# Three streams of expert tiles change from the first to the second half of the inner columns at turns 10, 13 and 16 instead of all at turn 13

**Profiler page.** The page is one execution under the profiler, slowest core; times in us unless marked ns, Lnnn a source line. Parts: engine busy times, 40 slices in busy tenths (PEclk is TensorE's granted clock), DMA queues, the critical chain, the costliest instruction groups (busy, mean ns, idle before and its releaser), DMA issues.

```text
span 2980.4 us, 42253 instructions; the slowest of 8 cores (2891.4 to 2980.4 us)
## 1 busy us (share of the span) xinstructions
PE 2487.8 (83%) x14242; PEld 1172.6 (39%) x14242; DVE 1130.8 (38%) x1794; ACT 948.9 (32%) x1371; POOL 955.2 (32%) x1176
## 2 busy tenths in 40 slices
PE   5668999888867888889838887888777988979997
PEld 2333444444433333344413343444433344434443
DVE  4324775961111211112202232323545466566333
ACT  2433111767755222232311222222523033041210
POOL 2221120111121555556624564652212221221211
PEclk9889999999988999999968999999889999989999
DMA  8543999779996556928699889495789998998874
GB/s 194 176 128 86 155 136 177 148 119 163 157 164 170 117 162 143 218 61 189 152 194 219 214 186 245 103 256 194 246 199 224 215 207 231 156 242 172 161 173 98
DMA packets 236976, 517.90 MB, mean 174 GB/s; under 512 B 80608, under 2 KB 93152, under 8 KB 227680
## 3 DMA queue, kind: packets, MB, share of 16 engines
q0 software_dynamic: 152256, 292.31, 55.6%
q1 hardware_dynamic: 84512, 222.90, 23.0%
HBM read 1232.04 MB, written 141.62 MB: 461 GB/s over the span
## 4 chain that ended last, share of the span: by engine, by line
PE 53%; DMA 14%; another core or an unknown queue 10%; issue 8%; ACT 6%; DVE 5%; POOL 3%; SPq 1%; ACTq 0%; DVEq 0%; POOLq 0%
PE pb L1764 7%; PE pb L1741 6%; DMA wu<-eut,idxh 5%; PE pb L1459 5%; PE pb L1758 4%; PE pb L1468 4%; PE pb L807 4%; PE pb L813 4%; PE pb L1484 4%; PE pb L1205 3%; ACT eT L1264 3%; PE pb L1221 2%; DMA y<-d_y,slot 2%; PE pb L849 2%
## 5 line engine op out<-in xcount | busy, mean ns | idle before, releaser
L1345 POOL DMA_INDIRECT wg<-egt,idxg x312 | 309.0, 990 | 352.4 <-PE pb L1468 142.5
L1459 PE MATMUL pb<-wg,xT 128*128 128x512 bf16 x1248 | 315.4, 392 | 98.3 <-DMA wg<-egt,idxg 61.5
L1559 DVE SCALAR_TENSOR_TENSOR eth<-eth,pb 128x512 f32<-128x512 f32 x156 | 106.9, 685 | 652.2 <-ACT eth L1523 613.0
L1264 ACT ACTIVATE eT<-pb,c_neg 128x1024 bf16<-128x1024 f32 (+1 forms) x320 | 300.3, 983 | 155.2 <-PE pb L1205 121.1
L1468 PE MATMUL pb<-wu,xT 128*128 128x512 bf16 x1248 | 314.8, 394 | 33.8 <-DMA wu<-eut,idxh 17.2
L1484 PE MATMUL pb<-wdn,hT 128*128 128x512 bf16 x1248 | 285.5, 382 | 46.1 <-DVE h L1565 39.5
L2161 POOL DMA_DIRECT2D ring<-l1w x280 | 150.6, 541 | 465.9 <-PE pb L1758 145.5
L1741 PE MATMUL pb<-cxn,ring 128*128 128x512 bf16 x1024 | 244.9, 399 | 65.1 <-ACT h L1886 64.3
L1764 PE MATMUL pb<-ring,h 128*128 128x512 bf16 x1024 | 222.9, 379 | 4.3 <-DMA ring<-l1w 4.1
L1459 PEld LDWEIGHTS pb<-wg,xT 128*128 128x128 bf16 x1248 | 116.4, 100 | 232.9 <-issue 133.4
L1468 PEld LDWEIGHTS pb<-wu,xT 128*128 128x128 bf16 x1248 | 123.9, 100 | 200.6 <-issue 68.8
(11 more groups left out here) (214 smaller groups left out, 3193.2 us busy)
## 6 DMA issues: line engine op xcount, KB each, us to landing
ring<-l1w POOLq DMA_DIRECT2D x280, 256.0 KB, 7.1
d_y<-yb SPq DMA_DIRECT2D x78, 512.0 KB
d_dt<-edt POOLq DMA_DIRECT2D x128, 256.0 KB
yp<-d_y SPq DMA_DIRECT2D x39, 512.0 KB
ring<-d_wl SPq DMA_DIRECT2D x72, 256.0 KB, 3.4
xf<-x SPq DMA_DIRECT2D x32, 512.0 KB, 7.8
wgu<-sgu POOLq DMA_DIRECT2D x16, 512.0 KB
d_sh<-ysb SPq DMA_DIRECT2D x32, 256.0 KB
```

The costliest lines, as they stand in the source:

```text
L1264: a.activation(t.eT[p % 2][:, 0:n], score_bank(t, p)[:, 0:n], AF.Exp, bias=t.neg10[:], scale=SCALE).then_inc(s["s_ex"], 1)
L1345: g.indirect_dma_start(out=t.wg[st][:, c, :, :].rearrange("p a b -> p (a b)"), out_offset=None, in_=aps["egt"], in_offset=ix(ap=t.idxg[:, ...
L1459: last = te.matmul(t.pb[b][:], t.xT[v % 2][:, kc, :], t.wg[st][:, 2 * sub + kc // 4, kc % 4, :], start=(kc == 0), stop=(kc == 7))
```

**Old kernel.**

| | before |
|---|---|
| time, median of 3 | 3003.68 us (2982.61 to 3133.96) |
| profiled execution | 2981.99 us |
| span of its slowest core (core 1) | 2980.4 us |
| spans of cores 0 to 7 | 2961.4, 2980.4, 2891.4, 2970.0, 2916.5, 2946.7, 2924.0, 2932.0 us |
| PE, DVE, ACT, POOL busy | 83%, 38%, 32%, 32% of the span |
| DMA | 517.90 MB, mean 174 GB/s |
| queue of the GpSimd loads | 292.31 MB, 55.6% of the 16 engines' span |

**Computes.**

```python
logits = xt @ gate_w.T
_, idx = jax.lax.top_k(logits + beta, K)                      # K = 2
probs = jax.nn.sigmoid(jnp.take_along_axis(logits, idx, axis=-1))
c = jnp.zeros((B, E), xt.dtype).at[jnp.arange(B)[:, None], idx].add(probs)
g = jnp.einsum('bh,ehm->bem', xt, gate_proj_w)
u = jnp.einsum('bh,ehm->bem', xt, up_proj_w)
h = jax.nn.silu(g) * u
eo = jnp.einsum('bem,emh->beh', h, down_proj_w)
combined = jnp.einsum('beh,be->bh', eo, c)
```

**Patch.** A table `LO`/`HI` now gives the tiles of each stream for each half. First half: stream 0 has tiles 0 to 9 (10 turns), stream 1 has 22 down to 10 (13 turns), stream 2 has 23 to 38 (16 turns). Second half: 0 to 15 (16 turns), 28 down to 16 (13 turns), 29 to 38 (10 turns). Each stream still has 26 turns. Since the cuts between streams differ per half, the index tables `idxg`, `idxu` and `idxh` exist once per half; a few small vectors of layer 1 move to another place in SBUF to make room. `y_done`, the add of `yp` and its loads ask `visit` for the half instead of comparing with `NJ`.

```diff
@@ alloc_all
+    l1c0 = cn.pos - 512
...
-    t.idxg = sb(nc, cn, "idxg", [128, NJ], I32)
-    t.idxu = sb(nc, cn, "idxu", [128, NJ], I32)
+    t.idxg = [sb(nc, cn, f"idxg{i}", [128, NJ], I32) for i in range(2)]
+    t.idxu = [sb(nc, cn, f"idxu{i}", [128, NJ], I32) for i in range(2)]
...
-    t.idxh = nc.alloc_sbuf_tensor_at("idxh", [128, NJ], I32, offset=lat0)
+    t.idxh = [nc.alloc_sbuf_tensor_at("idxh0", [128, NJ], I32, offset=lat0),
+              sb(nc, cn, "idxh1", [128, NJ], I32)]
@@ router
-    v.memset(t.eq[:, 0:1], 0.0)
-    v.tensor_tensor(t.eq[:, 1:13], t.ej[:, 1:13], t.ej[:, 0:12], ALU.is_equal)
-    v.tensor_tensor(t.eq[:, 13:26], t.ej[:, 13:26], t.ej[:, 14:27], ALU.is_equal)
-    n = own(v.tensor_tensor(t.eq[:, 26:NJ], t.ej[:, 26:NJ], t.ej[:, 25:NJ - 1], ALU.is_equal))
...
+    for hf in range(2):
+        n = own(v.memset(t.eq[:], 0.0))
+        yield "step"
+        for st in range(3):
+            a, b = LO[hf][st], HI[hf][st]
+            if st == 1:
+                e = v.tensor_tensor(t.eq[:, a:b - 1], t.ej[:, a:b - 1], t.ej[:, a + 1:b],
+                                    ALU.is_equal)
+            else:
+                e = v.tensor_tensor(t.eq[:, a + 1:b], t.ej[:, a + 1:b], t.ej[:, a:b - 1],
+                                    ALU.is_equal)
+        n = own(e)
+        yield "step"
+        n = own(v.tensor_scalar(t.eq[:], t.eq[:], BIG, t.rc[:, 102:103], ALU.mult, ALU.add))
+        yield "step"
+        for d, rows in ((t.idxg, 1024.0), (t.idxu, 128.0), (t.idxh, 512.0)):
+            n = own(v.scalar_tensor_tensor(t.ix[:], t.ej[:], rows, t.eq[:], ALU.mult, ALU.add))
+            yield "step"
+            e = v.tensor_copy(d[hf][:], t.ix[:])
...
@@ order of the visits
+LO = [[0, 10, 23], [0, 16, 29]]
+HI = [[10, 23, 39], [16, 29, 39]]
+
 def visit(v):
-    hf, r, st = v // NJ, (v % NJ) // 3, v % 3
-    return hf, st, 25 - r if st == 1 else 13 * st + r
+    r, st = v // 3, v % 3
+    n0 = HI[0][st] - LO[0][st]
+    hf = int(r >= n0)
+    q = r - n0 * hf
+    return hf, st, HI[hf][st] - 1 - q if st == 1 else LO[hf][st] + q
+
+def count(v, hf):
+    return sum(visit(w)[0] == hf for w in range(v))
@@ pool_w (idxh and idxu likewise)
-                                 in_=aps["egt"], in_offset=ix(ap=t.idxg[:, j:j + 1], axis=0),
+                                 in_=aps["egt"], in_offset=ix(ap=t.idxg[hf][:, j:j + 1], axis=0),
@@ pool_exp
-        if w == NJ:
+        if w == 3 * HI[0][0]:
             wait_cv(g, s, 32)
@@ y_done
-    if v < NJ:
-        e.wait_ge(s["s_y"], v + 1)
-    else:
-        e.wait_ge(s["v_y"], v - NJ + 1)
+    hf = visit(v)[0]
+    e.wait_ge(s["v_y" if hf else "s_y"], count(v + 1, hf))
@@ act_exp
-        if 0 < v <= NJ:
+        if v > 0 and visit(v - 1)[0] == 0:
             y(v - 1)
@@ dve_exp
-        if w > NJ:
+        if w > 0 and visit(w - 1)[0] == 1:
             y(w - 1)
@@ sp_exp
     def yload(v):
-        j = visit(v)[2]
-        if v < NJ + 2:
-            sp.wait_ge(s["s_y"], v - NJ + 1)
-        else:
-            sp.wait_ge(s["v_y"], v - NJ - 1)
-        u = v - NJ
+        j, m = visit(v)[2], count(v, 1)
+        u = first[j]
+        assert u < v - 2
+        if m >= 2:
+            sp.wait_ge(s["v_y"], m - 1)
         sp.wait_ge(s[f"yst{u % 2}"], 16 * (u // 2 + 1))
-        sp.dma_start(out=t.yp[v % 2][:], in_=dram["y"][tk(j), :]).then_inc(s[f"ysd{v % 2}_yp"], 16)
+        sp.dma_start(out=t.yp[m % 2][:], in_=dram["y"][tk(j), :]).then_inc(s[f"ysd{m % 2}_yp"], 16)
...
-        if NJ <= v < NV - 2:
+        if v < NV - 2 and visit(v + 2)[0] == 1:
             yload(v + 2)
```

More of the change, by code:

```diff
@@ L290, in alloc_all @@
     t.b2r = sb(nc, U, "b2r", [128, C], F32)
-    t.l1v = sb(nc, U, "l1v", [128, 7, 8], F32)
-    t.b1 = sb(nc, U, "b1", [128, 32], F32)
+    L = Bump(l1c0, l1c0 + 512)
+    t.l1v = sb(nc, L, "l1v", [128, 7, 8], F32)
+    t.b1 = sb(nc, L, "b1", [128, 32], F32)
     assert U.pos <= rs0 + 98304
@@ L298, in alloc_all @@
     assert U.pos <= rs0 + 147456
[L299 to L302, removed]
+    t.decay = sb(nc, L, "decay", [128, 8], F32)
+    t.dth = sb(nc, L, "dth", [128, 8], F32)
+    t.first = sb(nc, L, "first", [128, 8], F32)
+    t.carry = sb(nc, L, "carry", [128, 8], F32)
     t.um = sb(nc, U, "um", [128, NT, 2], F32)
@@ L1015, in dve_router @@
     yield "step"
-    v.memset(t.eq[:, 0:1], 0.0)
-    v.tensor_tensor(t.eq[:, 1:13], t.ej[:, 1:13], t.ej[:, 0:12], ALU.is_equal)
-    v.tensor_tensor(t.eq[:, 13:26], t.ej[:, 13:26], t.ej[:, 14:27], ALU.is_equal)
-    n = own(v.tensor_tensor(t.eq[:, 26:NJ], t.ej[:, 26:NJ], t.ej[:, 25:NJ - 1], ALU.is_equal))
[L1020 to L1035, removed]
+    for hf in range(2):
[17 more added lines that the diff above has]
+            e = v.tensor_copy(d[hf][:], t.ix[:])
+            if hf == 1 and rows == 512.0:
+                e.then_inc(s["v_route"], 1)
+            else:
+                n = own(e)
+                yield "step"
     v.wait_ge(s["s_pv"], 1)
@@ L1351, in pool_w @@
                              out_offset=None, in_=aps["eut"].rearrange("b p c -> (b p) c"),
-                             in_offset=ix(ap=t.idxh[:, j:j + 1], axis=0),
+                             in_offset=ix(ap=t.idxh[hf][:, j:j + 1], axis=0),
                              element_offset=(hf * 2 + piece) * 128 * 4096,
@@ L1359, in pool_w @@
         g.indirect_dma_start(out=t.wdn[st][:].rearrange("p s a b -> p (s a b)"), out_offset=None,
-                             in_=dram[f"dt{hf}"], in_offset=ix(ap=t.idxu[:, j:j + 1], axis=0),
+                             in_=dram[f"dt{hf}"], in_offset=ix(ap=t.idxu[hf][:, j:j + 1], axis=0),
                              bounds_check=t.r1023, oob_is_err=False).then_inc(s[f"ew2_{st}"], 16)
@@ L1570, in y @@
         v.wait_ge(s[f"yst{w % 2}"], 16 * (w // 2))
-        v.wait_ge(s[f"ysd{w % 2}_yp"], 256 + 16 * ((w - NJ) // 2 + 1))
+        m = count(w, 1)
+        v.wait_ge(s[f"ysd{m % 2}_yp"], 256 + 16 * (m // 2 + 1))
         b = 2 * ((3 * w + 5) % 2)
@@ L1574, in y @@
             last = v.tensor_tensor(t.yb[w % 2][:, cs(half)], t.pb[b + half][:],
-                                   t.yp[w % 2][:, cs(half)], ALU.add)
+                                   t.yp[m % 2][:, cs(half)], ALU.add)
         last.then_inc(s["v_y"], 1)
@@ L1589, in sp_exp @@
     sp.wait_ge(s["aos1"], 64)
+    first = {visit(v)[2]: v for v in range(NV) if visit(v)[0] == 0}
     def yload(v):
-        j = visit(v)[2]
-        if v < NJ + 2:
-            sp.wait_ge(s["s_y"], v - NJ + 1)
-        else:
-            sp.wait_ge(s["v_y"], v - NJ - 1)
-        u = v - NJ
+        j, m = visit(v)[2], count(v, 1)
[3 more added lines that the diff above has]
+            sp.wait_ge(s["v_y"], m - 1)
         sp.wait_ge(s[f"yst{u % 2}"], 16 * (u // 2 + 1))
-        sp.dma_start(out=t.yp[v % 2][:], in_=dram["y"][tk(j), :]).then_inc(s[f"ysd{v % 2}_yp"], 16)
+        sp.dma_start(out=t.yp[m % 2][:], in_=dram["y"][tk(j), :]).then_inc(s[f"ysd{m % 2}_yp"], 16)
     for v in range(NV):
         j = visit(v)[2]
-        if v == 36:
-            yload(NJ)
-            yload(NJ + 1)
         if v == NV - 12:
```

**Predicted.** The expert stage was taken as PE-bound at about 12.5 us a visit, with indirect DMA binding where several streams want weights; 67 us removed, 42 back, so 3003.68 - 25 = 2979 us, range 2918 to 3035 us.

**Effect.** The kernel now needs 1.2% more time.

The changed kernel takes 3041.05 us (median of 10 runs, 3014.78 to 3254.74) against 3000.85 us before (median of 10). The ratio is 1.0122, with a 95% interval of 1.0069 to 1.0175: it became slower.

The account below looks back on a forecast made before the run.

Parts of the forecast that it names:

- a DMA jam of about 67 us: Expert stage, change of half on core 1: 620 instructions take 200 us instead of 132, lower clock of 0.72 included.
- new jams: Expert stage after the change: three loads within a turn need about 105 us against 62, giving three or four jams.
- 42 us in sum: Expert stage: of the 67 us about 42 come back in jams of 10 to 20 us, a net gain of 25.
- the old burst: Change of half before the change: about five loads keep the DMA full for some 200 us, 40 us each.
- The way to the slower side: Slowest core: runs of three streams end in the same turn, jams cost 90 us, 3027 us; over 2% slower 0.10.
- Five more DVE steps and mixed y copies: Five more short DVE steps in the router and the mixed order of the y copies: claimed to lie off the path.

Follow-up runs that it names:

- the turns 13, 16, 10: Changed kernel with streams 0, 1, 2 restarting at turns 13, 16, 10 instead of 10, 13, 16: 2955 us against 2982 us before, ratio 0.9893.

**Why the prediction was wrong.**

The main cause of the measured loss is the new order of the tiles. It brings loads of new weights together that lay apart before. On cores 2 and 4 all three streams reach a new expert in turn 5 and again in turn 19, and four loads each fall into turns 9 to 10 and 13 to 16. A core's time lost in long visits is what its visits of over 14 us take beyond 12.5 us. Core 2 loses 221 us in this way instead of 114 and ends as the slowest core at 3038 us, where it was the fastest at 2891 us. With the old order put back into the changed code the kernel was within 0.4% of before; with the same three restart turns given to other streams, so that no three loads meet in a turn on those cores, core 2 lost 74 us and the kernel was 1.1% faster than before. The number of loads is not the cause: with the turns of streams 0 and 2 exchanged core 2 loads as much as in the change (286.02 MB on the queue of these loads, 279.73 MB before) and lost 99 us, where the change, run beside it, lost 212 us.

Step by step:

- *The restart of all three streams at turn 13 is a DMA jam of about 67 us that the change takes away.* The size was right. With every load but those at the start and the restarts left out, the old order lost 62 to 70 us in long visits on each core. The new turns left 17 to 44 us of it, and the slowest core gained 39 us (2915 to 2876 us).
- *The same loads come back in new jams, because run ends of the streams fall within a turn.* The mechanism was right, and the places were close: turns 4 to 5, 8.5 to 10, 14.5 to 16 and 19 were named, and on core 2 the long visits are at 5.0 to 5.2, 9.1 to 10.0, 13.1 to 15.0 and 19.0 to 19.2.
- *Each new jam costs 10 to 20 us, 42 us in sum, so 25 us are gained.* This is the step that failed. The jams of core 2 measured 36, 47, 60 and 43 us, 186 us together. The estimate itself had three loads needing 105 us with 62 on hand (a turn of 37 us and two visits), a shortfall of 43 us, and that is near what was measured (36 to 47 us for a group of three or four). The 105 us are 35 a load, where the same estimate had read 40 off the old burst. The shortfall was then cut to 10 to 20 us on the thought that true run lengths would spread the ends. On cores 2 and 4 they do the opposite: with 5, 4, 4, 5, 5, 5, 4 and 4 tiles per expert, three streams change expert at exactly turn 5 and again at turn 19. And where they do spread them by a visit or two, as on core 5, the four crowds still took 25, 45, 59 and 47 us.
- *The sum was made for core 1, the slowest before.* The metric is the slowest core, and a change that moves waits by the routing of each core can make another one the slowest. Even on core 1 no steady gain shows. Its waits for wg and wu fell from 79 to 46 us in one profile of the change and were 78 us in another, where the four crowds took 2, 17, 52 and 12 us, 82 together instead of 42; its median in that set of runs was 2940 us, against 2946 before. Core 2 had 89 us to spare to core 1 before and lost 147. A mean run length of about 4.5 tiles is nearly the same for all eight cores and cannot show this. The tile counts of each core could be worked out from the input ahead of time and set into both orders.
- *The way to the slower side, three streams ending in the same turn on the slowest core with 3027 us, was named but given a chance of 0.10 for over 2% and stood behind the forecast of a small gain.* It is what happened, on a core that only became the slowest by it. That 3027 us lies near the measured time is in part luck: it stood for 90 us of new jams on the core that was the slowest before, and the runs showed 186 us of jams on a core that had 89 us to spare.
- *Five more DVE steps and mixed y copies cost nothing.* Nearly: the changed code with the old order was 0.36% slower (0.03 to 0.70%). What that is stays open.

Two more things go with such a jam; how much each adds to it was not measured, and with a DMA share of 0.98 to 1.02 in the windows of the jams the transfers alone keep the DMA busy. GpSimd issues all loads in the order of the visits, and each first waits until PE has left the buffer: on core 2 these waits of the gate weights came to 255 us after the change and 160 us before. The Trainium skill states, under DMA: Bandwidth & Descriptors, section "Anatomy of one DMA — SWDGE (gpsimd) path", that DMA engines do not wait on semaphores and that any such wait happens on the issuing sequencer before dispatch; these waits of GpSimd agree with that. And the clock falls in the pauses of PE: in the jam of turn 5 the granted clock was 0.78 for 0.98 before, and the first eight matmuls after the wait of 11.92 us took 3.57 us, the 1.2 GHz level, where the same eight take 1.89 us in the visits ahead of it.

**What to carry to other kernels.**

When streams share one path for their loads, write down the turn of every load for every core from the real input, not from a mean, before the order is changed. Spreading one fixed burst gains only if the free times of the others are kept: here the same spread restarts gave 1.2% more or 1.1% less time by which stream got which turn. A change whose effect depends on data is judged on the core that it makes the slowest, not on the one that is the slowest now. And one profile of a core is not enough for its waits: those of core 1 for wg and wu were 46 us in one execution of the changed kernel and 78 us in another.

**What the runs showed of the hardware that was not expected.**

The four cores of one die ran the ordinary visits more slowly than those of the other, with the same instructions. In the profile of before, the median visit takes 12.67, 13.10, 12.21 and 12.64 us on cores 0 to 3 and 11.25 or 11.26 us on cores 4 to 7. In that of the change it takes 14.05, 13.83, 12.95 and 12.94 us on cores 0 to 3 and 11.25 us on the others. On the chip where the old order, the turns 13, 16, 10 and the two kernels without run-end loads ran, it is the reverse: 11.25 or 11.26 us on cores 0 to 3 and 12.2 to 12.8 us on cores 4 to 7, in all four. Where the ordinary visits are quicker the same loads are waited for longer: cores 2 and 4 have the same tile counts, and before the change PE waited 88 us for wg and wu on core 2, with visits of 12.21 us, and 129 us on core 4, with visits of 11.25 us. In the trace the slow visits have gaps of 1 to 2 us that end with VectorE's h, and short pauses between matmuls that nothing in the profile explains (47.1 us ahead of the gate matmuls on core 1 in the first profile of the change, 19.6 us before). The same tile counts on cores 2 and 4 gave 3021 and 2994 us in the change run again: with visits slower by about 1.5 us (12.76 to 11.26 us at the median) core 2 is the later one, though it lost less in long visits (212 and 228 us). What sets the two speeds was not found.
